# Two unread TensorE products ahead of each step in the thinly filled turns of a software-pipelined graph network

**Trace summary.** One profiled execution on the slowest core, in us unless ns is written; L12 is line 12 of the kernel. 1 busy time (PEld: TensorE's weight loads), 2 busy tenths in 40 slices (PEclk: granted clock), 3 DMA queues, 4 the chain that ended last, 5 costly groups with the idle time before them and its releaser, 6 DMA issues.

```text
span 4745.4 us, 106985 instructions
## 1 busy us (share of the span) xinstructions
PE 4445.9 (94%) x29320; PEld 3463.7 (73%) x29320; DVE 3093.7 (65%) x12996; ACT 2862.3 (60%) x8453; POOL 1029.5 (22%) x974
## 2 busy tenths in 40 slices
PE   6999999999999999999999999999999999999997
PEld 4777777777777777777777777777777777777764
DVE  3576666666666666666666666666666666666653
ACT  2466566566566566566566566666666665665653
POOL 1222222221221221221221221222222222222210
PEclk8999999999999999999999999999999999999996
DMA  2000000000100000100100000010010000000000
GB/s 75 26 30 31 19 30 23 27 30 19 32 29 19 32 29 19 32 30 18 32 30 18 31 31 18 29 32 18 29 32 18 30 30 20 30 23 27 25 19 10
DMA packets 126095, 128.18 MB, mean 27 GB/s; under 512 B 7744, under 2 KB 124480, under 8 KB 125504
## 3 DMA queue, kind: packets, MB, share of 16 engines
q1 hardware_dynamic: 125632, 124.20, 8.2%
HBM read 107.40 MB, written 16.78 MB: 26 GB/s over the span
## 4 chain that ended last, share of the span: by engine, by line
PE 77%; issue 11%; DVE 8%; ACT 1%; DVEq 1%; POOL 1%; DMA 0%; SPq 0%; POOLq 0%; ACTq 0%
PE bank_B L456 24%; PE bank_D L456 15%; PE bank_A L456 14%; PE bank_C L456 9%; PE bank_D L538 5%; PE bank_A L538 5%; DVE pr_D L753 2%; POOL rstd_A L298 1%; DVE pr_C L809 1%; PE bank_D L553 1%; PE bank_B L486 1%; PE bank_C L538 1%; DVE z_D L714 1%; PE bank_C L486 1%; PE bank_C L663 1%
## 5 line engine op out<-in xcount | busy, mean ns | idle before, releaser
L412 ACT ACTIVATE pr_A<-pr_A,nmax_A 128x256 f32<-128x256 f32 x1024 | 512.1, 508 | 56.9 <-DVE nmax_A L753 56.7
L753 DVE CUSTOM_DVE_ANT_0 pr_D<-bank_D,mask_D 128x256 f32<-128x256 f32 x1024 | 382.7, 421 | 232.0 <-PE bank_D L456 230.5
L412 ACT ACTIVATE pr_D<-pr_D,nmax_D 128x256 f32<-128x256 f32 x1024 | 507.1, 502 | 2.3 <-DVE nmax_D L753 2.3
L417 ACT ACTIVATE pT_D<-bank_D 128x512 f32<-128x512 f32 x512 | 303.4, 593 | 295.1 <-PE bank_D L538 294.7
L456 PE MATMUL bank_B<-hT_B,w_s 128*128 128x256 f32 x2048 | 476.4, 381 | 0.3 <-ACT hT_B L388 0.2
L456 PE MATMUL bank_B<-w_s,ffT 128*128 128x256 f32 x2048 | 474.0, 379 | 0.0
L538 PE MATMUL bank_D<-ident,pr_D 128*128 128x128 f32 x2048 | 328.5, 285 | 134.0 <-DVE nmax_D L753 128.1
L456 PEld LDWEIGHTS bank_B<-w_s,ffT 128*128 128x128 f32 x2048 | 379.1, 190 | 47.2 <-issue 1.0
L753 DVE CUSTOM_DVE_ANT_0 pr_A<-bank_A,mask_A 128x256 f32<-128x256 f32 x1024 | 381.3, 420 | 46.0 <-PE bank_A L456 40.9
L456 PEld LDWEIGHTS bank_B<-hT_B,w_s 128*128 128x128 f32 x2048 | 375.9, 191 | 45.9 <-ACT hT_B L388 1.3
L538 PEld LDWEIGHTS bank_D<-ident,pr_D 128*128 128x128 f32 x2048 | 245.0, 145 | 212.0 <-DVE nmax_D L753 152.2
(11 more groups left out here) (166 smaller groups left out, 10169.1 us busy)
## 6 DMA issues: line engine op xcount, KB each, us to landing
adji_A<-adj SPq DMA_DIRECT2D x64, 256.0 KB, 2.7
xin_A<-x SPq DMA_DIRECT2D x64, 256.0 KB, 2.8
adji_B<-adj SPq DMA_DIRECT2D x64, 256.0 KB, 3.2
xin_B<-x SPq DMA_DIRECT2D x64, 256.0 KB, 3.4
adji_C<-adj SPq DMA_DIRECT2D x64, 256.0 KB, 3.9
adji_D<-adj SPq DMA_DIRECT2D x64, 256.0 KB, 4.0
out<-xo SPq DMA_DIRECT2D x64, 256.0 KB, 2.2
w_s<-w SPq DMA_DIRECT2D x2, 1024.0 KB, 9.0
```

Of the source, the lines that this page charges most:

```text
L412: nc.scalar.activation(pr[s][:, h % GROUP, t, :], pr[s][:, h % GROUP, t, :], ACT.Exp, scale=-1.0, bias=nmax[s][:, h, t:t + 1], accum_out=r ...
L417: nc.scalar.activation(pT[s][:, h % GROUP], b[h % 2][:], ACT.Copy).then_inc(sem(s, "pT_ready"), 1)
L753: V.tensor_tensor_reduce(pr[s][:, h % GROUP, t, :], b[h % 2][:, t, :], mask[s][:, t, :], -1.0, HUGE, ALU.add, ALU.min, nmax[s][:, h, t:t + ...
```

**Starting point.**

| | before |
|---|---|
| time, median of 3 runs | 4747.41 us (4745.05 to 4749.88) |
| the profiled execution's own time | 4747.14 us |
| its span in the profile | 4745.4 us |
| mean granted TensorE clock | 0.981 |
| busy: PE, PEld, VectorE, ScalarE, GpSimd | 4445.9, 3463.7, 3093.7, 2862.3, 1029.5 us |
| chain that ended last, share by engine | PE 77%, issue 11%, DVE 8%, ACT 1% |

**Computes.**

```
h = relu(layernorm(x)); x = x + L0(h, adj)   # q,k,v; 8 heads of 32; masked softmax; Wo; LN; W1, W2; LN
h = relu(layernorm(x)); x = x + L1(h, adj)   # relu(h W_upd + mean of neighbours' h W_msg + bias)
h = relu(layernorm(x)); x = x + L2(h, adj)   # 4 heads of 64; scores by edge type; softmax; LN per head
h = relu(layernorm(x)); x = x + L3(h, adj)   # q,k,v; 8 heads of 32; masked softmax; Wo + bo
```

**Patch.** In turns 1, 2, 67 and 68 TensorE executes two more products ahead of every step of its list, except ahead of a `scores` step; steps in which TensorE has no part get them too. Each product has 128x128 float32 weights (a block of the output weights of stage A) and the 128x128 identity, and writes into a bank of a stage that has no graph in this turn; nobody reads it. In turns 67 and 68 TensorE first waits once until stage A has finished its last graph.

```diff
+            def at_work(i):
+                return [s for s in "ABCD" if any(step[0] == s for step in steps_at(i))]
+
+            def fill(i):
+                idle = "D" if "D" not in at_work(i) else "A"
+                for u in range(2):
+                    mm(bank[idle][0][:, u, 0:P], wo_s["A"][:, u, 0:P], ident[:], True, True)
+
             def go(i):
+                few = isinstance(i, int) and len(at_work(i)) < 3
+                if few and "A" not in at_work(i):
+                    pe.wait_ge(sem("A", "r1_ready"), graphs)
                 for s, at, what, arg in steps_at(i):
+                    if few and what not in ("scores",):
+                        fill(i)
                     b = bank[s]
```

**After the run.** Run time stayed within half a per cent, up by 0.48%.

| | before | after |
|---|---|---|
| time, median of 6 runs each | 4746.23 us (4741.42 to 4749.88) | 4768.38 us (4766.26 to 4770.75) |
| ratio to before, 95% interval | | 1.0048 (1.0035 to 1.0061) |
| span in the profile | 4745.4 us | 4766.4 us |
| mean granted TensorE clock | 0.981 | 0.994 |

The account below looks back on a forecast made before the run. The prediction took in-order TensorE, with fills longer than their waits, to set the changed turns' lengths: +1, +14, +3 and -2 us, sum +16, other turns only shifting; 4763 us, between 4744 and 4781, slower.

Parts of the forecast that it names:

- The main cause of the loss: Changed turns: TensorE works in order, so fills longer than the wait they stand in push the next step back.
- A product of this size costs two records: Each place: a float32 product is two records, a fill four, about 0.44 us fast, 1.1 us slow; 222 fills about 98 us.
- The clock stays at its fast level through most of these turns: Turns 1, 2, 67, 68: fills keep TensorE near full, so the fast clock is expected through most of them.
- slow fills: Turn 1's first microseconds: fills at the slow clock, within 7 us that also covers waits no fill covers.
- What the clock gives back is less than what the fills take: Four changed turns: own work at fast rates plus fills, against the stretch before, comes to +16 us in sum.
- forecast: Length change by turn: turn 1 +1 us, turn 2 +14, turn 67 +3, turn 68 -2.
- Turn 67 was put at 53 us: Turn 67, 50 us before: own work 21, fills 28, waits 4 for the last normalisation, 53 us: +3.
- Turn 2 was put at 71 us: Turn 2, 57 us before: own work 37, fills 33, waits 1, 71 us: +14.
- The sum, +16: All four changed turns together: +16 us; the other turns only shift.
- The strongest way to the other side: Fills cheaper or wholly in waits, fast clock saves some 30 us on the chain: about 4725 us; faster by over 0.2%: 0.15.

**Why the prediction was right, and which terms were mis-sized.**

The forecast was 4763 us, slower, between 4744 and 4781; measured were 4768.38 us. The main cause of the loss is the one it named: two unread products at each of 222 places (a fill is the two at one place) took 104.7 us of the chain of waits. TensorE works in order, and in turns 2 and 67, where two stages are at work, this is more than the waits can take and the clock can give back: turn 2 grew by 17.9 us and turn 67 by 9.1. With the fills taken out of just these two turns, and left in turns 1 and 68 with one stage at work, the kernel took 4744.92 us, ratio 1.000 (0.999 to 1.0009) to before. With one product at each place it took 4736.92 us, 0.9976 (0.9966 to 0.9985).

*A product of this size costs two records, a fill 0.44 us at the fast clock.* Right: the trace has 888 records, four for each place, and on the chain twelve of them take 1.34 us, 0.45 for a fill.

*The clock stays at its fast level through most of these turns.* Right: the granted clock was 1.00 in turns 1, 2 and 68 and 0.91 in turn 67, where it had been 0.65, 0.83, 0.50 and 0.64. The first microseconds of turn 1 are an exception that the profile's clock column does not show. It reads 1.00 from the start of the trace, where no product has run yet, but the first four fills take 0.95 us each, as slow as the fills at 0.50 in turn 67; the prediction had put slow fills there.

```profile
25.52 3.79 PE bank_D L456 x16
```

The Trainium skill, page "TensorE: Matmul & The Clock Gate", Part 1 on the clock gate, says that the default state is throttled and that activity releases it; the traces agree in turn 1, from 48 to 54 us, with 0.50 at 3.60 of 6 us busy before and 1.00 at 6.00 after, and in the slow first fills. With products of 32 columns, though, the clock stayed at 0.50 while TensorE's records filled 12.00 of 12.00 us (last section).

*What the clock gives back is less than what the fills take.* Right. Summed over the chain of waits, in us (own work and fills are the pieces on TensorE, waits are all other pieces):

| turn | own TensorE work, before to after | waits, before to after | fills | change | forecast |
|---|---|---|---|---|---|
| 1 | 30.7 to 18.9 | 16.5 to 2.0 | 26.1 | -0.1 | +1 |
| 2 | 37.6 to 36.0 | 16.5 to 1.0 | 35.1 | +17.9 | +14 |
| 67 | 32.7 to 23.8 | 17.6 to 5.4 | 30.2 | +9.1 | +3 |
| 68 | 16.5 to 9.3 | 9.9 to 1.0 | 13.3 | -2.9 | -2 |

Together the fills brought 104.7 us, own work fell by 29.5 and waits by 51.1: +24 us in the four turns. Own work on the chain fell by 11.8, 8.9 and 7.2 us in turns 1, 67 and 68, but only by 1.6 in turn 2. That small figure does not measure the clock. Before, TensorE was busy for 45.31 us of the 54.16 of turn 2, of which 37.6 lay on the chain: the two stages already worked in each other's waits. After, it is busy for 71.91 us of 72.05, and without the 35.1 of fills that is about 37. So it had some 9 us idle, the clock gave back some 8 more, and 35.1 us of fills do not go into that.

*Mis-sized terms.* Turn 67 was put at 53 us and took 59.4. It starts at the slow clock (two fills in 2.00 us, where the fast clock gives 0.89), then waits 4.5 us for the last graph's normalisation, after which the clock is low again for a while (two fills in 1.69 us); so its own work was 23.8 us where 21 had been taken, the fills 30.2 where 28, the waits 5.4 where 4. Turn 2 was put at 71 us and took 72.05, but its length before was read as 57 us from the next load, where the same instructions give 54.2; hence +14 for +17.9. These two misses come to 10 us. The sum, +16, is only 5 us short of the 21 us between the spans because turns 1 and 68 came out 2 us better than forecast and the rest of the kernel happened to be 3 us shorter; that closeness is partly luck.

*The strongest way to the other side: fills that fall wholly into the waits, with some 30 us from the faster clock, about 4725 us.* The two figures do not fit each other: 30 us off 4747 would be 4717. Own work on the chain did shrink by 29.5 us with two products, but the fills did not fall into the waits. With one product at each place the kernel did become faster, by 10 us of the 22 that 4725 stands for: turn 1 fell from 47.1 to 39.9 us and turn 68 from 26.4 to 19.6, at a granted clock of 1.00 in both, while turn 2 still rose by 4.2 us.

**What to carry to other kernels.**

Work that is added only to hold TensorE's clock has to be measured against the waits it is to stand in, turn by turn: here two products at a place, 0.44 us, were too much in the turns with two stages (+17.9 and +9.1 us), while one product, 0.22 us, held nearly the same clock (1.00 in three of the four turns and 0.89 for 0.91 in turn 67) and made the kernel 10 us faster. Where two stages already fill each other's waits there is little to win: half of the 35.1 us of fills in turn 2 came out as lost time, and even with one product that turn grew by 4.2 us. One product in the one-stage turns alone was not tried. After adding such work, look both at the granted clock and at whether the added work itself now makes up the chain of waits.

**What the runs showed of the hardware that was not expected.**

Products of 32 columns in place of 128 left the clock low with TensorE full. This is the kernel with the short products, in turn 1 (stretch, length, PE busy and its records, granted clock, DMA share, GB/s):

```profile
48.00:60.00 12.00, 12.00 (x58) 0.50 0.00 0
```

The records fill 12.00 of 12.00 us and the granted clock is 0.50 (1.2 GHz); with 128 columns at the same places it was 1.00 in this stretch, and the whole kernel 95 us faster. The two kernels differ in the columns of the fills alone; why the short ones did not hold the clock, no run shows. And a quarter of the columns made four records with their weight loads shorter by a fifth only, 0.36 us for 0.44 at the fast clock. A busy share in the profile is thus no proof that the clock is up: the clock's own column has to be read beside it, and at the start of a trace, where the column read 1.00 while sixteen fill records took 3.79 us in place of 1.79, the durations of the records too.
